# Head rows of K and Q stacked by way of DRAM instead of by ScalarE moves, in a two-layer cross-attention kernel

## The chip, the cores and the metric

The kernel runs on one core of a Trainium2 chip. The metric is the device time of one execution in microseconds (us).

## What is computed

Sixteen samples, each with `x` and a context `ctx_2048`, both 256 x 512. Two layers follow each other:

```
# layer 0, per sample: a non-local block without softmax
g, theta, phi = conv1x1(ctx), conv1x1(x), conv1x1(ctx)
y   = ((theta^T phi) / N) g^T
x1  = batchnorm(conv1x1(y)) + x
# layer 1: attention with 16 heads of 32
a       = layernorm(ctx) * gamma + beta
Q, K, V = x1 Wq^T, a Wk^T, a Wv^T
attn    = softmax(mask(Q K^T / sqrt(32)))
out     = x1 + tanh(gate) * (attn V) Wo^T
```

The result must be right to nearly float32. TensorE multiplies in a rounded format, so every operand is split in a high part (rounded) and a low part (the rest), and a product is made of high*high, high*low and low*high.

## The kernel before

**Stages and turns.** Samples are pipelined. `turn(cb, nb, pb)` attends sample `cb` (transposed scores, exp, values, output product), projects sample `nb` (layer 0, then K, Q, V and a first pass over its scores, which finds row maxima) and prepares sample `pb` (phi, g, theta, layer norm). There are 17 turns: `turn(None, 0, 1)`, called turn 0 here, `turn(0, 1, 2)`, a hardware loop over 13 turns, `turn(14, 15, None)` and `turn(15, None, None)`. So 15 turns have both a current and a next sample. Each engine has its own program with the turns written out by hand; semaphores tie them (`after`, L71).

**The stacks.** For a head, the score product wants the three passes at once, so its operands are stacked on partitions: `kst` holds for each of 16 heads rows 0 to 31 = K high, 32 to 63 = K high again, 64 to 95 = K low, row 96 the mask, rows 97 and 98 ones; `qst` holds rows 0 to 31 = Q high, 32 to 63 = Q low, 64 to 95 = Q high again, then rows for the ones and the maxima. A matmul over 97 or 99 rows is then the whole exact product of a head. K and Q come out of projection as `ks` and `qs` (`qs` is a view of the tile `gp`, and has that name in the trace): 128 partitions = 4 heads x 32, part 0 high, part 1 low, 4 groups of 256 columns. Stacking therefore moves rows of other partitions to partitions 0 to 31, 32 to 63 and 64 to 95.

**How it is stacked before.** The work is done by halves of 8 heads (256 KB for one part of one half).

- ScalarE evacuates the high part (`high`, L526), VectorE makes the low part from it (`low`, L736).
- ScalarE copies the high part to rows 0 to 31: `move` (L536 to L542), four `activation` copies of 32 x 512 for each half of K and of Q, 16 a turn.
- SyncE fills the low rows with four DMAs of 64 KB each (`low_rows`, L255) and repeats the high rows with one DMA of 256 KB inside the stack tile (`high_again`, L262), once the moves are done.
- The mask row is one more DMA a half (L269), which first waits until the current sample's transposed scores of that half have read the old stack.

All transfers of a half count up one semaphore, `half_in[half]`, by `HALF_IN`, 11 transfers of 16. TensorE's `scores(n)` (L1042) waits for it at n = 0 and n = 8:

```
if n % 8 == 0:
    after(pe, half_in[n // 8], nb, HALF_IN)
```

**What sets the order.** Queues run in program order. SyncE's is the one that matters here; its `turn` (L308) is, in the loop, the context load, `stack_k` of half 0, the repeat of K's high rows, the load of `xin`, `stack_q` of half 0, `stack_k` of half 1, its repeat, `stack_q` of half 1, four rows of maxima, the output store. A DMA that has to wait holds up all behind it. On TensorE the transposed scores of the current sample (L1079, `kst` and `qst` of the old sample) alternate with the projections; `scores(0)` comes after the fourth tile of Q, four matmuls of V and one `attend`, and `scores(8)` some 8 us later, between V's and the output product's matmuls. In turn 0 there is no current sample, and SyncE issues both halves of K first.

Of the kernel before, what the change touches and what calls it, by code (L numbers as in the profile page):

```python
# [12 lines left out]
P = 128  # L13
# [22 lines left out]
def two_layer_cross_attention(  # L36
# [19 lines left out]
    with ExitStack() as ctx:  # L56
# [83 lines left out]
        o32 = a32  # L140
        x1T = xs[:, :, :].rearrange("p a (k t) -> p a k t", k=KN)
# [39 lines left out]
        HALF_IN = (2 * 5 + 1) * 16  # L181
        x_in, c_in = sem("x_in", 16), sem("c_in", 16)
        half_in = [sem(f"half{i}_in", HALF_IN) for i in range(2)]
        k_moved = [sem(f"k_moved{i}", 4) for i in range(2)]
        q_moved = [sem(f"q_moved{i}", 4) for i in range(2)]
# [52 lines left out]
        def _(sp):  # L238
# [11 lines left out]
            def low_rows(s, half, dst, low, row, done):  # L250

                after_plain(sp, done, s, half + 1)
                d = dst[:, :, :].rearrange("p (f j g) t -> p f j g t", f=2, j=4)
                for j in range(4):
                    sp.dma_start(d[row:row + DH, half, j, :, :].bitcast(F32),  # L255
                                 low[DH * j:DH * j + DH, 2 * half:2 * half + 2, :].bitcast(F32)
                                 ).then_inc(half_in[half][0], 16)

            def high_again(s, half, dst, row, moved):

                after_plain(sp, moved[half], s, 4)
                sp.dma_start(dst[row:row + DH, 8 * half:8 * half + 8, :].bitcast(F32),  # L262
                             dst[0:DH, 8 * half:8 * half + 8, :].bitcast(F32)).then_inc(half_in[half][0], 16)

            def stack_k(s, half):
# [6 lines left out]
                low_rows(s, half, kst, ks[:, 1, :, :], 2 * DH, KL_done)  # L272

            def stack_q(s, half):
                low_rows(s, half, qst, qs[:, 1, :, :], DH, QL_done)
                high_again(s, half, qst, 2 * DH, q_moved)
# [31 lines left out]
            def turn(cb, nb, pb):  # L308
                if pb is not None and cb is not None:
                    load_c(pb)  # L310
                if nb is not None:
                    stack_k(nb, 0)
                    if cb is None:
                        stack_k(nb, 1)
                    high_again(nb, 0, kst, DH, k_moved)
                    if pb is not None and cb is not None:
                        load_x(pb)
# [5 lines left out]
                    high_again(nb, 1, kst, DH, k_moved)  # L323
                    stack_q(nb, 1)

# [116 lines left out]
        def _(act):  # L442
# [61 lines left out]
            def turn(cb, nb, pb):  # L504
# [31 lines left out]
                def move(dst, src, half, j, done, moved):  # L536

                    after(act, ST_full, nb, 8 * half - 8)
                    after(act, done, nb, half + 1)
# [35 lines left out]
                for k in range(8, 12):  # L575
                    exp(k)
                    if projects:
                        k_move(0, k - 8)
# [703 lines left out]
```

## Time and profile before

| | |
|---|---|
| runs, us | 771.47, 772.63, 772.22; median 772.22 |
| profiled execution, us | 771.48 |
| its span, first to last instruction, us | 769.6 |
| mean granted TensorE clock | 0.995 |
| busy: TensorE / weight loads / VectorE / ScalarE / GpSimd | 98% / 83% / 76% / 67% / 46% |
| moved by DMA | 64.7 MB, mean 84 GB/s |
| share of the chain that ended last | TensorE 91%, VectorE 3%, DMA 2% |

Busy shares are of the span. A matmul is counted as busy until its modelled end, so a full row for TensorE says that it never ran dry, not that it is at its peak. The DMA share is the mean busy share of 16 DMA engines; in a short window it can pass 1, since a packet counts where it starts. The chain is followed back from the last instruction, each step to what released it.

### The profile page before, as it was taken

What the parts mean: (1) busy time and instruction counts of PE and PEld (TensorE: products, weight loads), DVE (VectorE), ACT (ScalarE), POOL (GpSimd) and SP (SyncE); (2) the same over time, 40 slices, a digit from 0 to 9 for tenths busy, and PEclk for the clock granted to TensorE, in tenths of its full rate; (3) what the DMA queues carried; (4) which work ended last, traced back from release to release, by engine and by line L of the source; (5) the groups of instructions that cost most, each with busy time, mean ns of one, the idle gap of its engine ahead of it and who ended that gap; (6) DMA issues with size and microseconds to landing.
All of it is one profiled execution on the core that took longest, in us unless ns stands there. A gap on an engine that the chain in (4) does not pass through costs nothing.

```text
span 769.6 us, 17826 instructions
## 1 busy us (share of the span) xinstructions
PE 752.9 (98%) x6024; PEld 642.4 (83%) x6024; DVE 587.5 (76%) x1016; ACT 517.6 (67%) x870; POOL 355.6 (46%) x363
## 2 busy tenths in 40 slices
PE   6988999999999999999999999999999999999998
PEld 6877888888889888888888889888888888889875
DVE  7667777867878687777968778787787968787686
ACT  5576867667585766867667585776758677586733
POOL 4354455445445453455455445553444545445501
PEclk9999999999999999999999999999999999999999
DMA  8341513224141332413224142322513134150221
GB/s 272 93 114 41 127 57 87 54 69 123 56 110 49 94 79 69 123 56 89 49 74 118 56 123 61 85 63 69 123 56 96 43 88 105 63 130 30 58 56 56
DMA packets 33686, 64.73 MB, mean 84 GB/s; under 512 B 7410, under 2 KB 9090, under 8 KB 31618
## 3 DMA queue, kind: packets, MB, share of 16 engines
q1 hardware_dynamic: 33666, 64.46, 30.8%
q8 instruction: 12, 0.20, 0.1%
q14 instruction: 8, 0.07, 0.0%
HBM read 21.90 MB, written 8.40 MB: 39 GB/s over the span
## 4 chain that ended last, share of the span: by engine, by line
PE 91%; DVE 3%; DMA 2%; ACT 1%; SPq 1%; issue 1%; ACTq 0%; DVEq 0%
PE D L916 23%; PE C L916 22%; PE E L916 11%; PE ST L1079 8%; PE PV L1103 8%; PE ST L1042 5%; PE PV L1113 3%; PE D L1042 3%; PE PV L975 2%; PE C L1000 2%; PE D L925 2%; DMA qst<-qst 1%; SPq L255 1%; PE PV L1056 1%; ACT kst L541 1%
## 5 line engine op out<-in xcount | busy, mean ns | idle before, releaser
L420 POOL TENSOR_TENSOR pts<-pt 128x256 f32<-128x256 f32 x240 | 174.9, 742 | 216.8 <-ACT pt L515 142.6
L515 ACT ACTIVATE pt<-ST 128x512 f32<-128x512 f32 x248 | 138.9, 587 | 106.4 <-PE ST L1079 106.4
L753 DVE RECIPROCAL rec<-PV 128x256 f32<-128x256 f32 x62 | 109.0, 1758 | 26.1 <-PE PV L1113 22.2
L809 DVE TENSOR_REDUCE nmx<-ST 128x2 f32<-128x512 f32 x160 | 106.7, 683 | 11.6 <-PE ST L1042 10.4
L916 PE MATMUL C<-wv,cs 128*128 128x512 f32 x384 | 109.3, 396 | 0.0
L916 PE MATMUL D<-cs,wk 128*128 128x256 f32 x768 | 101.1, 281 | 0.0
L916 PE MATMUL D<-xs,wq 128*128 128x256 f32 x768 | 100.7, 281 | 0.0
L916 PE MATMUL E<-wo,os_ 128*128 128x512 f32 x360 | 99.7, 399 | 0.1
L1079 PE MATMUL ST<-qst,kst 99*128 99x256 f32 x496 | 96.5, 292 | 0.0
L916 PEld LDWEIGHTS D<-cs,wk 128*128 128x128 f32 x768 | 95.0, 188 | 0.2
L916 PEld LDWEIGHTS D<-xs,wq 128*128 128x128 f32 x768 | 94.9, 188 | 0.0
L1079 PEld LDWEIGHTS ST<-qst,kst 99*128 99x128 f32 x496 | 75.2, 190 | 16.2 <-ACT pt L515 7.0
L541 ACT ACTIVATE qst<-gp 32x512 fp32r<-32x512 f32 x128 | 80.7, 630 | 4.1
L541 ACT ACTIVATE kst<-ks 32x512 fp32r<-32x512 f32 x128 | 80.4, 628 | 2.7
L809 DVE TENSOR_REDUCE nmx<-D 128x2 f32<-128x512 f32 x96 | 63.2, 688 | 13.0 <-PE D L1042 13.0
L916 PEld LDWEIGHTS E<-wo,os_ 128*128 128x128 f32 x360 | 62.4, 189 | 9.8 <-DVE res L829 0.4
L916 PEld LDWEIGHTS C<-wv,cs 128*128 128x128 f32 x384 | 64.4, 189 | 6.3
L1042 PE MATMUL ST<-kst,qst 97*128 97x256 f32 x320 | 67.0, 293 | 0.2
L1103 PE MATMUL PV<-pt,vt 128*32 128x256 f32 x992 | 66.4, 385 | 0.0
L399 POOL TENSOR_TENSOR os_<-a,os_ 128x512 fp32r<-128x512 f32 x30 | 38.9, 1297 | 57.1 <-DVE os_ L769 57.1
L1042 PEld LDWEIGHTS ST<-kst,qst 97*128 97x128 f32 x320 | 56.0, 191 | 9.8 <-DVE nmx L809 1.1
L736 DVE TENSOR_TENSOR ks<-D,ks 128x512 fp32r<-128x512 f32 x32 | 22.1, 692 | 50.1 <-ACT ks L526 50.1
(123 smaller groups left out, 1219.2 us busy)
## 6 DMA issues: line engine op xcount, KB each, us to landing
cin<-ctx SPq DMA_DIRECT2D x16, 512.0 KB, 3.7
xin<-x SPq DMA_DIRECT2D x16, 512.0 KB, 4.5
kst<-ks SPq DMA_DIRECT2D x128, 64.0 KB
kst<-kst SPq DMA_DIRECT2D x32, 256.0 KB
qst<-gp SPq DMA_DIRECT2D x128, 64.0 KB
qst<-qst SPq DMA_DIRECT2D x32, 256.0 KB
out<-res SPq DMA_DIRECT2D x15, 512.0 KB, 3.0
pt<-wkT SPq DMA_DIRECT2D x1, 1024.0 KB, 8.0
```

Source lines behind the costliest of these rows:

```text
L399: pool.tensor_tensor(os_[:, 1, 2 * i:2 * i + 2, :], o32[:, 2 * i:2 * i + 2, :], os_[:, 0, 2 * i:2 * i + 2, :].bitcast(F32), ALU.subtract). ...
L420: pool.tensor_tensor(pts[:, k % 4, :], pt[:, k % 8, 0:C], pt[:, k % 8, C:2 * C], ALU.add).then_inc(pts_done[0], 1)
L515: act.activation(pt[:, k % 8, :], TB[k % len(TB)][:, :], ACT.Exp, scale=SCALE).then_inc(exp_done[0], 1)
L541: act.activation(dst[0:DH, n:n + 2, :], src[DH * j:DH * j + DH, 0, 2 * half:2 * half + 2, :].bitcast(F32), ACT.Copy).then_inc(moved[half][ ...
L736: dve.tensor_tensor(dst, bank_[:, :].rearrange("p (a t) -> p a t", a=2), hi.bitcast(F32), ALU.subtract).then_inc(done[0], 1)
L753: dve.reciprocal(rec[:, :], src[:, C:2 * C]).then_inc(rec_done[0], 1)
L809: dve.tensor_reduce(nmx[:, :, n], SB[n][:, :].rearrange("p (a s) -> p a s", a=2), AX.X, ALU.max, negate=True).then_inc(max_done[0], 1)
L916: last = pe.matmul(dst, left(a, k), right(b, k), start=(n == 0), stop=(n == len(jobs) - 1))
L1042: last = pe.matmul(SB[n][:, t * C:(t + 1) * C], qst[0:R_MASK + 1, n, t * P:(t + 1) * P], kst[0:R_MASK + 1, n, :], start=True, stop=True)
L1079: last = pe.matmul(TB[k % len(TB)][:, s * C:(s + 1) * C], kst[0:R_ALL, n, s * P:(s + 1) * P], qst[0:R_ALL, n, :], start=True, stop=True)
L1103: pe.matmul(dst[DH * j:DH * j + DH, 0:C], vt[:, s, DH * h:DH * h + DH], pt[:, (g % 2) * 4 + j, s * C:(s + 1) * C], start=(s == 0), stop=(s ...
L1113: last = pe.matmul(dst[DH * j:DH * j + DH, C:2 * C], ones[:, :], pts[:, j, :], start=True, stop=True)
```

## The change

The moves on ScalarE, the four small DMAs and the repeat go. The high and the low part of a half are each stored whole, 128 rows of 2 KB, to a DRAM buffer (`kb`, `qb`), and three loads bring them back as 32 rows of 4 x 2 KB: high, high again, low. A half now has 7 transfers into the stack, the loads wait for the stores' semaphores (`kH_out` and so on), and a store waits until the stack of the sample before has been loaded. In `turn` on SyncE the stores of K come first, and `load_x` moves ahead of `stack_k` of half 0.

```diff
--- before.py
+++ after.py
@@ -138,6 +138,7 @@
         rstd = sb("rstd", [P, KC])
 
         o32 = a32
+        kb, qb = (nc.dram_tensor(n, (2, 2, P, 2 * C), F32, kind="Internal").ap() for n in ("kb", "qb"))
         x1T = xs[:, :, :].rearrange("p a (k t) -> p a k t", k=KN)
         aT = cs[:, :, :].rearrange("p a (k t) -> p a k t", k=KN)
         xk = xs[:, :, :].rearrange("p a (k n) -> p a k n", k=KC)
@@ -178,11 +179,11 @@
         wwT_done = sem("wwT_done", 0)
         bias_stored = sem("bias_stored", 0)
 
-        HALF_IN = (2 * 5 + 1) * 16
+        HALF_IN = (2 * 3 + 1) * 16
         x_in, c_in = sem("x_in", 16), sem("c_in", 16)
         half_in = [sem(f"half{i}_in", HALF_IN) for i in range(2)]
-        k_moved = [sem(f"k_moved{i}", 4) for i in range(2)]
-        q_moved = [sem(f"q_moved{i}", 4) for i in range(2)]
+        kH_out, kL_out = [sem(f"kH_out{i}", 16) for i in range(2)], [sem(f"kL_out{i}", 16) for i in range(2)]
+        qH_out, qL_out = [sem(f"qH_out{i}", 16) for i in range(2)], [sem(f"qL_out{i}", 16) for i in range(2)]
         mrow_in, stored = sem("mrow_in", 64), sem("stored", 16)
 
         pg_full, th_full, aT_full = sem("pg_full", 2), sem("th_full", 1), sem("aT_full", 2)
@@ -247,20 +248,25 @@
                 after_plain(sp, xL_done, s, 0)
                 sp.dma_start(xin[:, :, :], x[s].rearrange("(k p) n -> p k n", p=P)).then_inc(x_in[0], 16)
 
-            def low_rows(s, half, dst, low, row, done):
-
+            def store_part(s, half, part, src, dst, done, out_):
+
+                after_plain(sp, half_in[half], s, 0)
                 after_plain(sp, done, s, half + 1)
-                d = dst[:, :, :].rearrange("p (f j g) t -> p f j g t", f=2, j=4)
-                for j in range(4):
-                    sp.dma_start(d[row:row + DH, half, j, :, :].bitcast(F32),
-                                 low[DH * j:DH * j + DH, 2 * half:2 * half + 2, :].bitcast(F32)
-                                 ).then_inc(half_in[half][0], 16)
-
-            def high_again(s, half, dst, row, moved):
-
-                after_plain(sp, moved[half], s, 4)
-                sp.dma_start(dst[row:row + DH, 8 * half:8 * half + 8, :].bitcast(F32),
-                             dst[0:DH, 8 * half:8 * half + 8, :].bitcast(F32)).then_inc(half_in[half][0], 16)
+                sp.dma_start(dst[half, part],
+                             src[:, part, 2 * half:2 * half + 2, :].rearrange("p g c -> p (g c)").bitcast(F32)
+                             ).then_inc(out_[half][0], 16)
+
+            def load_rows(half, dst, row, src, part):
+                sp.dma_start(dst[row:row + DH, 8 * half:8 * half + 8, :].rearrange("p (j g) c -> p j (g c)", j=4).bitcast(F32),
+                             src[half, part].rearrange("(j d) c -> d j c", d=DH)).then_inc(half_in[half][0], 16)
+
+            def store_k(s, half):
+                store_part(s, half, 0, ks, kb, KH_done, kH_out)
+                store_part(s, half, 1, ks, kb, KL_done, kL_out)
+
+            def store_q(s, half):
+                store_part(s, half, 0, qs, qb, QH_done, qH_out)
+                store_part(s, half, 1, qs, qb, QL_done, qL_out)
 
             def stack_k(s, half):
                 after_plain(sp, ST_full, s, 8 * half - 8)
@@ -269,11 +275,18 @@
                 sp.dma_start(kst[R_MASK:R_MASK + 1, 8 * half:8 * half + 8, :].bitcast(F32),
                              mask_bias[s].rearrange("(o n) -> o n", o=1).unsqueeze(1).to_broadcast([1, 8, C])
                              ).then_inc(half_in[half][0], 16)
-                low_rows(s, half, kst, ks[:, 1, :, :], 2 * DH, KL_done)
+                after_plain(sp, kH_out[half], s, 16)
+                load_rows(half, kst, 0, kb, 0)
+                load_rows(half, kst, DH, kb, 0)
+                after_plain(sp, kL_out[half], s, 16)
+                load_rows(half, kst, 2 * DH, kb, 1)
 
             def stack_q(s, half):
-                low_rows(s, half, qst, qs[:, 1, :, :], DH, QL_done)
-                high_again(s, half, qst, 2 * DH, q_moved)
+                after_plain(sp, qH_out[half], s, 16)
+                load_rows(half, qst, 0, qb, 0)
+                load_rows(half, qst, 2 * DH, qb, 0)
+                after_plain(sp, qL_out[half], s, 16)
+                load_rows(half, qst, DH, qb, 1)
 
             def load_weight(n):
                 for k0, k1, place in stage[n]:
@@ -309,20 +322,24 @@
                 if pb is not None and cb is not None:
                     load_c(pb)
                 if nb is not None:
-                    stack_k(nb, 0)
+                    store_k(nb, 0)
+                    if cb is None:
+                        stack_k(nb, 0)
+                    store_k(nb, 1)
+                    if pb is not None and cb is not None:
+                        load_x(pb)
                     if cb is None:
                         stack_k(nb, 1)
-                    high_again(nb, 0, kst, DH, k_moved)
-                    if pb is not None and cb is not None:
-                        load_x(pb)
+                    else:
+                        stack_k(nb, 0)
+                    store_q(nb, 0)
                     stack_q(nb, 0)
                     if cb is None:
                         load_x(pb)
                     else:
                         stack_k(nb, 1)
-                    high_again(nb, 1, kst, DH, k_moved)
+                    store_q(nb, 1)
                     stack_q(nb, 1)
-
                     for half in range(2):
                         for a, s in enumerate((mH_done, mL_done)):
                             after_plain(sp, s, nb, half + 1)
@@ -533,17 +550,6 @@
 
                 x1T_high = lambda i: high(x1T_full, CB[i], x1T, i, x1TH_done, th_full, 1)
 
-                def move(dst, src, half, j, done, moved):
-
-                    after(act, ST_full, nb, 8 * half - 8)
-                    after(act, done, nb, half + 1)
-                    n = 8 * half + 2 * j
-                    act.activation(dst[0:DH, n:n + 2, :], src[DH * j:DH * j + DH, 0, 2 * half:2 * half + 2, :].bitcast(F32),
-                                   ACT.Copy).then_inc(moved[half][0], 1)
-
-                k_move = lambda half, j: move(kst, ks, half, j, KH_done, k_moved)
-                q_move = lambda half, j: move(qst, qs, half, j, QH_done, q_moved)
-
                 def values(i):
                     if cb is not None:
                         after(act, PV_full, cb, 4)
@@ -574,25 +580,14 @@
                     k_high(1)
                 for k in range(8, 12):
                     exp(k)
-                    if projects:
-                        k_move(0, k - 8)
                 if projects:
                     q_high(0)
-                    q_move(0, 0)
-                    q_move(0, 1)
                 exp(12)
-                if projects:
-                    q_move(0, 2)
-                    q_move(0, 3)
                 exp(13)
                 exp(14)
                 exp(15)
                 if projects:
                     q_high(1)
-                    for j in range(4):
-                        k_move(1, j)
-                    for j in range(4):
-                        q_move(1, j)
                 if pb is not None and cb is None:
                     c_high(pb)
                 if projects:
```

Two places where the order changes. First SyncE in the turn with current sample 14 and next sample 15, from the mask row of K's half 1 to the last transfer into Q's half 1. Before (L255 low rows, L262 repeat, L269 mask):

```order
98 L269 DMA kst<-mask_bias 1x8x256 [waits ST_full]
99 L255 DMA kst<-ks 32x512 [waits KL_done]
100 L255 DMA kst<-ks 32x512 x3
101 L262 DMA kst<-kst 32x2048 [waits k_moved1]
102 L255 DMA qst<-gp 32x512 [waits QL_done]
103 L255 DMA qst<-gp 32x512 x3
104 L262 DMA qst<-qst 32x2048 [waits q_moved1]
```

And after (L275 mask, L255 store, L260 load):

```order
129 L275 DMA kst<-mask_bias 1x8x256 [waits ST_full]
130 L260 DMA kst<-kb 32x4x512 [waits kH_out1]
131 L260 DMA kst<-kb 32x4x512
132 L260 DMA kst<-kb 32x4x512 [waits kL_out1]
133 L255 DMA qb<-gp 128x512 [waits QH_done,half1_in]
134 L255 DMA qb<-gp 128x512 [waits QL_done,half1_in]
135 L260 DMA qst<-qb 32x4x512 [waits qH_out1]
136 L260 DMA qst<-qb 32x4x512
137 L260 DMA qst<-qb 32x4x512 [waits qL_out1]
```

The waits for ScalarE's moves are gone. Between the store of Q and its first load there is a wait for the store's landing, and the store of Q stands behind the three loads of K.

Second ScalarE in the loop turn, from the evacuation of Q's half 0 to that of half 1 and the moves. Before (L515 exp, L526 evacuation, L541 moves):

```order
123 L526 ACTIVATE gp<-D 128x512 [waits Q_full,M_full]
124 L541 ACTIVATE qst<-gp 32x512 [waits QH_done,ST_full] x2
...
127 L515 ACTIVATE pt<-ST 128x512 [waits ST_full]
128 L541 ACTIVATE qst<-gp 32x512 [waits QH_done,ST_full] x2
...
135 L526 ACTIVATE gp<-D 128x512 [waits Q_full,M_full]
136 L541 ACTIVATE kst<-ks 32x512 [waits KH_done,ST_full] x4
137 L541 ACTIVATE qst<-gp 32x512 [waits QH_done,ST_full] x4
```

After, the same stretch (L532 exp, L543 evacuation, L557 values):

```order
103 L543 ACTIVATE gp<-D 128x512 [waits Q_full,M_full]
...
106 L532 ACTIVATE pt<-ST 128x512 [waits ST_full]
...
112 L532 ACTIVATE pt<-ST 128x512 [waits ST_full]
113 L543 ACTIVATE gp<-D 128x512 [waits Q_full,M_full]
...
115 L557 ACTIVATE vt<-C 128x512 [waits V_full,PV_full]
```

All 16 moves are out of ScalarE's turn; the evacuations and exps keep their order.

## Rows read from the trace of the kernel before

**Rows 1.** The page: engines' busy us and share; DMA share in 40 slices.
```profile
PE 752.9 (98%) x6024; PEld 642.4 (83%) x6024; DVE 587.5 (76%) x1016; ACT 517.6 (67%) x870; POOL 355.6 (46%) x363
...
DMA  8341513224141332413224142322513134150221
```
**Rows 2.** Busy by window, one loop turn: length, engines, clock, DMA share, GB/s.
```profile
229.85:275.70 45.85, 45.85 (x373) 39.33 (x372) 35.74 (x63) 31.89 (x54) 22.17 (x23) 1.00 0.30 81
```
**Rows 3.** Waits: who waited for whom, us in total, times, longest.
```profile
PEld D L1042 <- DMA qst<-qst: 4.1, 6, 2.1
...
PE D L1042 <- DMA qst<-qst: 2.3, 2, 1.9
```
**Rows 4.** Timeline of a loop turn, VectorE and ScalarE: start, us, what.
```profile
397.12 0.69 DVE L736 TENSOR_TENSOR ks<-D,ks 128x512 fp32r<-128x512 f32 x1 [1.99 <-ACT ks L526]
...
402.84 0.60 ACT L526 ACTIVATE gp<-D 128x512 fp32r<-128x512 f32 x1
...
408.70 0.59 ACT L526 ACTIVATE gp<-D 128x512 fp32r<-128x512 f32 x1
```
**Rows 5.** Timeline, SyncE's queue: the same loop turn, and the last stores.
```profile
406.77 0.53 SPq L262 DMA_DIRECT2D qst<-qst  x1
408.31 0.72 SPq L269 DMA_DIRECT2D kst<-mask_bias  x1
...
415.13 0.55 SPq L262 DMA_DIRECT2D qst<-qst  x1
...
766.45 1.04 SPq L338 DMA_DIRECT2D out<-res  x2
```
**Rows 6.** Timeline of the same turn, TensorE's score matmuls.
```profile
407.76 0.41 PE L1079 MATMUL ST<-qst,kst 99*128 99x256 f32 x2
...
410.46 0.50 PE L1042 MATMUL D<-kst,qst 97*128 97x256 f32 x2
...
418.56 0.40 PE L1042 MATMUL D<-kst,qst 97*128 97x256 f32 x2
```
**Rows 7.** The chain that ended last: start, us from issue to landing, transfer.
```profile
0.74 3.35 DMA cin<-ctx
...
46.99 3.63 DMA qst<-qst
...
93.70 2.99 DMA qst<-qst
```
**Rows 8.** Costliest groups: the moves; busy us, mean ns of one.
```profile
L541 ACT ACTIVATE qst<-gp 32x512 fp32r<-32x512 f32 x128 | 80.7, 630 | 4.1
L541 ACT ACTIVATE kst<-ks 32x512 fp32r<-32x512 f32 x128 | 80.4, 628 | 2.7
```
**Rows 9.** DMA issues: count, KB each, us from issue to landing.
```profile
out<-res SPq DMA_DIRECT2D x2, 256.0 KB, 2.0
```
**Rows 10.** Busy by window: `kst<-kst`, the last two stores, 64 KB moves.
```profile
413.00:414.25 1.25, 1.25 (x8) 1.08 (x7) 1.25 (x3) 1.20 (x3) 0.82 (x1) 1.00 0.98 210
767.25:768.85 1.60, 0.00 (x0) 0.00 (x0) 0.00 (x0) 0.00 (x0) 0.00 (x0) 0.84 0.85 328
...
411.50:412.00 0.50, 0.50 (x5) 0.41 (x4) 0.50 (x1) 0.48 (x2) 0.00 (x0) 1.00 0.53 131
```
**Rows 11.** Timeline of turn 0: ScalarE and TensorE.
```profile
30.52 0.60 ACT L526 ACTIVATE ks<-D 128x512 fp32r<-128x512 f32 x1 [3.70 <-PE D L916]
...
50.66 0.74 PE L1042 MATMUL D<-kst,qst 97*128 97x256 f32 x4 [1.91 <-DMA qst<-qst]
...
52.24 2.76 PE L916 MATMUL C<-wpg,cs 128*128 128x256 f32 x12
...
55.12 1.60 PE L916 MATMUL C<-wpg,cs 128*128 128x256 f32 x12
```

## The prediction

> **What bounds the kernel now.** The engine table came first [rows 1]: TensorE is busy 98% of the span, and the DMA digits are mostly 1 to 4. An average over stages decides nothing, so I cut out single turns of the loop. One is 45.85 us long, and TensorE has work in all 45.85 of them, at the full granted clock, while ScalarE works 31.89 [rows 2]. Nothing that is taken from ScalarE can shorten such a turn. What can change it is a wait that TensorE gets. The list of waits [rows 3] shows one that belongs to this change: TensorE waits for `qst<-qst`, the last transfer of a stack, 1.9 us at the most in the PE row and 4.1 us in six cases in the PEld row. The longest of these, 2.1 us, is in turn 0; the five others are 2.0 us together.
>
> So I followed what leads to the two gates, `scores(0)` and `scores(8)`, each of which waits for all DMAs of one half. In the loop turn that I read, ScalarE has the high part of Q's half 0 at 402.84 + 0.60 = 403.44, that of half 1 at 408.70 + 0.59 = 409.29 [rows 4]. SyncE issues the last DMA of half 0 at 406.77 and of half 1 at 415.13, and half 1 of K begins with the mask row at 408.31 [rows 5], since that waits for the transposed score matmul at 407.76. TensorE reaches `scores(0)` at 410.46 and `scores(8)` at 418.56 [rows 6]. With 2.99 us from issue to landing [rows 7] the old DMAs land at 409.8 and 418.1: 0.7 and 0.4 us to spare. The gates are narrow, and the new chains must be laid beside 410.46 and 418.56.
>
> **Prices.** Removed are 256 moves of 630 and 628 ns [rows 8], 10.1 us of ScalarE a turn. In the loop I cost this at nothing: TensorE's own work covers it, and in the reading above no PE wait leads to them but through the stack.
>
> A store takes 256 KB out of 128 rows. The two `out<-res` of the last turn have the same shape: 2.0 us from issue to landing [rows 9]. They ran at 328 GB/s with 0.85 of the engines busy [rows 10], which is 386 GB/s, so 262 KB hold the DMA engines for 0.68 us. The first was issued at 766.45 [rows 5] and traffic begins at 767.25: 0.8 us ahead of the data, so 0.5 behind it.
>
> A load takes 256 KB into 32 rows, and no row shows one out of DRAM. The nearest is `kst<-kst`, also into 32 rows: 210 GB/s at a share of 0.98 is 214 GB/s, so 262 KB hold the engines for 1.22 us [rows 10]; of its 2.99 us from issue to landing, 0.8 are ahead of the data and 1.0 behind. Below that stand 1.06 us (64 KB row moves, 131 GB/s at 0.53) and 0.68 us (the rate of 128 rows); above it, 0.2 us more of fixed time (`cin<-ctx` out of DRAM: 3.35 us for 512 KB [rows 7], less 1.36 of data). I take 1.22, because destination and size are the same and only the source differs.
>
> The Trainium skill (SBUF — State Buffer, section Door 1: The DMA port swizzle) says that a transfer's rate goes by how many of 16 ports its partitions reach, and that the first 32 partitions, or the first 64, reach 8. By it a load into 32 rows gets about half of the full rate whatever its source, so that it speaks against three of them a half; the 214 beside 386 GB/s agree.
>
> The old half of K or of Q put 0.5 MB on the engines, the new one 1.25 MB: 2 x 0.68 + 3 x 1.22 = 5.0 us of all 16 engines. SyncE issues 22 DMAs of the stacks a turn, before and after. What is new on its queue is the wait for a store's landing ahead of the loads: everything behind it, the next store too, stands still meanwhile.
>
> **Half 0 in the loop.** K has time: its second half is done at 397.12 + 0.69 = 397.8 [rows 4]. Two stores, `xin<-x`, the mask and three loads at 0.4 to 0.7 us an issue are out by 401.6, and their data is through by about 404.4. The Q store is issued at 403.5 and lands at 405.5. First load issued at 405.6, data from 406.4 to 406.4 + 3 x 1.22 = 410.1, landed at 411.1. Needed at 410.46: **a wait of 0.6 us**.
>
> **Half 1 in the loop.** The mask at 408.31 holds K's loads until 409.1; the engines are then busy until 410.1, so K's data runs to 413.7. The store of Q's high part, ready at 409.3, stands behind K's loads on SyncE (issued about 411.2) and behind their data: 413.7 to 414.4, landed 414.9. First Q load issued 415.0, data 415.8 to 419.5, landed 420.5. Needed at 418.56, by now 0.6 later: **1.3 us more**. Together 1.9 us in each of the 15 turns that have a current and a next sample: 28.5 us. The 2.0 us of old waits are part of what this replaces: 26.5.
>
> **Turn 0.** Here the four round trips stand in a row. K's high part is there at 30.52 + 0.60 = 31.1 [rows 11]: store landed 33.2, loads' data 34.1 to 37.8. K half 1 is stored behind it, 37.8 to 38.4, landed 38.9; data 39.8 to 43.5. Q half 0: stored by 44.2, landed 44.7, data 45.6 to 49.2. Then `xin<-x`, 512 KB at 386 GB/s, to 50.6; Q half 1 stored by 51.3, landed 51.8, data 52.7 to 56.3, landed 57.3. The old last DMA was issued at 46.99 and landed 3.63 later, at 50.6 [rows 7], and TensorE went on at 50.66 [rows 11]: **6.7 us later**. ScalarE's moves were on the old chain here; their removal is inside this sum.
>
> **Sum.** 26.5 + 6.7 = 33.2 us on the profiled execution's 771.48: 804.7. That execution is 0.74 under the median of the three runs shown, 772.22, so the forecast is 805.
>
> **Its ends.** With 1.06 us a load the same chains give 0.1 + 0.7 us a turn and 5 us in turn 0: 12 - 2 + 5, so 787. With 0.2 us more of fixed time at each chain of loads: 2.4 us a turn and 8 in turn 0, 36 - 2 + 8, so 814.
>
> [...]
>
> **Rivals.** *Loads as fast as 128 rows (faster).* The limit of `kst<-kst` may sit on its reading side, which also has 32 rows; out of DRAM it would be gone. With 0.68 us a load half 0 lands at 409.4. In half 1, K's data runs from 409.95 to 412.0, the store's to 412.7, landed 413.2, Q's from 414.1 to 416.1, landed 417.1. Both are ahead of the gates, and turn 0 ends at 50.8, 0.2 late. The old waits go: 771.5 - 1.8 = 769.7. It decides from about 1.0 us a load down, where half 1 lands before 418.56. For it: no row shows a slow write by itself. Against: the 64 KB moves, whose sources lie in other rows than their destination, are held to 247 GB/s too.
>
> *Half of it (same).* Rows 64 to 95 may be written beside rows 0 to 31, so that three loads cost 2.5 to 3 us. The gates are then just met in the loop, and turn 0 costs 1 to 3 us: 770 to 773.
>
> *The clock (slower still).* After the thin stretch that ends at 50.66 in turn 0, twelve matmuls took 2.76 us, and the same twelve 1.60 just after [rows 11]: a stretch at the lower of the two granted clocks. If the wait of 1.3 us brought one in each turn, at 1.2 us, 18 us come on top: 823. Against: the five short waits after turn 0 brought none, and TensorE is dense on both sides.
>
> *Engines slowed by the traffic.* In the window at a share of 0.98 TensorE is busy throughout at a clock of 1.00 [rows 10]; priced at nothing.
>
> **How the numbers follow.** The forecast with its ends, 787 to 814: 0.76. Fast loads: 0.12. Half of it: 0.08. Clock: 0.04. The range of 776 to 822 holds the first, reaches toward the gates' threshold for loads between 1.0 and 1.06 us, and leaves out some 0.2. A measurement of this kernel can tell about 0.2% (1.5 us) from no change. Faster by more: 0.12; within: 0.08; slower: 0.80.
>
> **What would show it.** Right: PE waits for `qst<-qb` of 0.4 to 0.8 us before `scores(0)` and 1 to 1.6 us before `scores(8)` in every loop turn; a loop turn of about 47.7 us; `scores(8)` of turn 0 near 57; traffic of about 214 GB/s at a full share while loads run; ScalarE near 357 us busy. Wrong: loop turns of 45.85 us, loads near 386 GB/s, or a turn that waits for another engine than the DMA's.

## The result, and the profile after

The changed kernel takes 835.1 us (median of four runs, 833.2 to 836.6) beside 772.4 us before: a ratio of 1.081, 95% interval 1.078 to 1.084, so 63 us slower. The forecast of 805, with a range up to 822, had the direction and the place of the loss, two waits of TensorE a turn for the stack of Q; its size lies above the range: 33 us were expected. The profiled execution took 834.76 us, its span is 832.5.

The page of the kernel after: TensorE and ScalarE busy, DMA share by slice, the chain, the landings.
```profile
PE 766.5 (92%) x6024; PEld 649.8 (78%) x6024; DVE 593.2 (71%) x1016; ACT 367.8 (44%) x614; POOL 353.2 (42%) x363
...
DMA  8561825537272552816356282543727255281621
...
PE 66%; DMA 23%; SPq 6%; DVE 2%; issue 2%; ACT 1%; ACTq 0%; DVEq 0%
...
kb<-ks SPq DMA_DIRECT2D x64, 256.0 KB, 2.1
qb<-gp SPq DMA_DIRECT2D x64, 256.0 KB, 5.2
```
TensorE's share went from 98% to 92% and ScalarE's from 67% to 44% [rows 1]. The chain is now one quarter DMA. The last two lines hold the first surprise: a store of K lands 2.1 us after its issue, as foreseen, and a store of Q, same shape and same target, 5.2 us.

Waits of TensorE:
```profile
PE D L1037 <- DMA qst<-qb: 45.4, 27, 2.8
```
Before there were 2.3 us in two cases [rows 3]. The 45.4 us are most of the 63. How they arise is seen in one turn. SyncE's queue:
```profile
381.81 0.39 SPq L249 DMA_DIRECT2D xin<-x  x1
...
383.31 1.30 SPq L260 DMA_DIRECT2D kst<-kb  x3
386.90 1.06 SPq L255 DMA_DIRECT2D qb<-gp  x2
389.86 1.27 SPq L260 DMA_DIRECT2D qst<-qb  x3
391.69 0.69 SPq L275 DMA_DIRECT2D kst<-mask_bias  x1
392.47 1.34 SPq L260 DMA_DIRECT2D kst<-kb  x3
393.98 0.84 SPq L255 DMA_DIRECT2D qb<-gp  x2
399.60 1.27 SPq L260 DMA_DIRECT2D qst<-qb  x3
```
TensorE in the same turn: the last transposed scores ahead, `scores(0)`, `scores(8)`.
```profile
391.12 0.41 PE L1074 MATMUL ST<-qst,kst 99*128 99x256 f32 x2
...
395.48 0.51 PE L1037 MATMUL D<-kst,qst 97*128 97x256 f32 x2 [1.58 <-DMA qst<-qb]
...
405.14 0.50 PE L1037 MATMUL D<-kst,qst 97*128 97x256 f32 x2 [1.39 <-DMA qst<-qb]
```
Read backwards: `scores(8)` waits for loads issued at 399.60, which waited 4.8 us for a store whose issue had ended at 394.82; that store stood on the DMA engines behind three loads of K, and these behind three of Q. The mask at 391.69 and that of before at 408.31 [rows 5] are the same instruction, so times of this turn are 16.6 us below those of the turn read before. `scores(0)` to `scores(8)` is 9.66 us here and was 8.10 [rows 6]; ahead of `scores(0)` there are 4.36 us from the last transposed scores (they were 2.70). The turn loses 1.66 + 1.56 = 3.2 us to waits, where 1.9 were forecast.

Busy by window in that turn: K's loads of half 0, still running 0.6 to 1.1 us after Q's store is issued at 386.90; Q's first stores and their end; a stretch of loads; half 1 from its first data to its last.
```profile
387.50:388.00 0.50, 0.50 (x9) 0.37 (x11) 0.50 (x2) 0.00 (x0) 0.00 (x0) 1.00 1.07 229
388.50:389.00 0.50, 0.50 (x16) 0.29 (x12) 0.47 (x4) 0.14 (x1) 0.00 (x0) 1.00 1.05 397
389.00:389.50 0.50, 0.50 (x11) 0.13 (x2) 0.43 (x5) 0.00 (x0) 0.00 (x0) 1.00 0.76 291
395.50:396.00 0.50, 0.50 (x3) 0.50 (x4) 0.47 (x2) 0.00 (x0) 0.00 (x0) 1.00 1.07 201
391.50:404.00 12.50, 10.67 (x71) 7.88 (x69) 8.90 (x13) 3.54 (x6) 3.59 (x5) 1.00 0.93 223
```
Stores run near 400 GB/s and loads into 32 rows near 200, both at a full share. The last row is 12.5 us long at a mean share of 0.93: the engines stop only for the landing of Q's store.

The loop turn is read off SyncE's queue: `xin` is loaded once a turn, and these two issues are 11 turns apart.
```profile
134.31 0.40 SPq L249 DMA_DIRECT2D xin<-x  x1
...
677.49 0.39 SPq L249 DMA_DIRECT2D xin<-x  x1
```
(677.49 - 134.31) / 11 = 49.4 us against 45.85 [rows 2]: 3.5 us a turn.

Turn 0: `scores(0)` and `scores(8)`, and the twelve matmuls that began at 55.12 before [rows 11]; then the busy row around them.
```profile
52.09 1.19 PE L1037 MATMUL D<-kst,qst 97*128 97x256 f32 x4 [6.85 <-issue]
58.89 1.22 PE L1037 MATMUL D<-kst,qst 97*128 97x256 f32 x4 [2.66 <-DMA qst<-qb]
...
64.11 1.59 PE L911 MATMUL C<-wpg,cs 128*128 128x256 f32 x12
```
```profile
50.50:64.00 13.50, 9.25 (x40) 8.64 (x41) 8.09 (x14) 3.51 (x5) 6.86 (x2) 0.50 0.45 135
446.00:450.00 4.00, 4.00 (x15) 3.34 (x15) 1.91 (x4) 0.60 (x1) 1.94 (x2) 0.57 0.78 212
```
Turn 0 is 58.89 - 50.66 = 8.2 us late at `scores(8)`, and 9.0 at the twelve matmuls, where the clock is now at its lower level (1.2 GHz) for 13.5 us, against 3.4 us in the kernel before. The second row is one of six later stretches at that level, of 3.4 us each; the kernel before has none in these turns. So 9 us are turn 0's and 15 x 3.5 = 52.5 us those of the other turns, 61.5 of the 62.9 by which the span grew.

### The profile page after: what moved, and what is told of

It is laid out like the page before. It is cut to its first block, busy times and chain, and to the rows that moved or that the text cites. A ratio compares the mean times of both kernels' runs of the same rounds, so it can differ in the third digit from the quotient of the medians.

```text
span 832.5 us, 17554 instructions
## 1 busy us (share of the span) xinstructions
PE 766.5 (92%) x6024; PEld 649.8 (78%) x6024; DVE 593.2 (71%) x1016; ACT 367.8 (44%) x614; POOL 353.2 (42%) x363
## 3 DMA queue, kind: packets, MB, share of 16 engines
q1 hardware_dynamic: 64386, 114.80, 48.9%
## 4 chain that ended last, share of the span: by engine, by line
PE 66%; DMA 23%; SPq 6%; DVE 2%; issue 2%; ACT 1%; ACTq 0%; DVEq 0%
PE D L911 17%; PE C L911 15%; DMA qb<-gp 12%; PE E L911 9%; DMA qst<-qb 8%; PE ST L1074 6%; PE PV L1098 4%; SPq L260 4%; PE ST L1037 3%; PE D L1037 2%; PE PV L1108 2%; PE PV L970 2%; PE D L920 2%; PE C L995 1%; SPq L275 1%
## 5 line engine op out<-in xcount | busy, mean ns | idle before, releaser
L532 ACT ACTIVATE pt<-ST 128x512 f32<-128x512 f32 x248 | 141.4, 599 | 169.4 <-PE ST L1074 169.4
L748 DVE RECIPROCAL rec<-PV 128x256 f32<-128x256 f32 x62 | 109.0, 1758 | 27.7 <-PE PV L1108 22.4
L911 PE MATMUL C<-wv,cs 128*128 128x512 f32 x384 | 114.2, 410 | 0.0
L804 DVE TENSOR_REDUCE nmx<-D 128x2 f32<-128x512 f32 x96 | 64.9, 690 | 47.9 <-PE D L1037 47.7
L1037 PE MATMUL D<-kst,qst 97*128 97x256 f32 x192 | 42.8, 309 | 52.3 <-DMA qst<-qb 45.4
L1037 PEld LDWEIGHTS D<-kst,qst 97*128 97x128 f32 x192 | 35.0, 198 | 71.1 <-DMA qst<-qb 42.0
L911 PEld LDWEIGHTS C<-wv,cs 128*128 128x128 f32 x384 | 67.3, 197 | 6.7
L1037 PE MATMUL ST<-kst,qst 97*128 97x256 f32 x320 | 70.1, 305 | 0.0
L387 POOL TENSOR_TENSOR cs<-cin,cs 128x1024 fp32r<-128x1024 f32 x15 | 35.6, 2376 | 79.8 <-ACT cs L468 79.8
L1037 PEld LDWEIGHTS ST<-kst,qst 97*128 97x128 f32 x320 | 59.7, 203 | 10.1
```

The source lines that it names most:

```text
L387: pool.tensor_tensor(cs[:, 1, :], cin[:, :, :].rearrange("p k n -> p (k n)"), cs[:, 0, :].bitcast(F32), ALU.subtract).then_inc(cL_done[0], 1)
L532: act.activation(pt[:, k % 8, :], TB[k % len(TB)][:, :], ACT.Exp, scale=SCALE).then_inc(exp_done[0], 1)
L748: dve.reciprocal(rec[:, :], src[:, C:2 * C]).then_inc(rec_done[0], 1)
L804: dve.tensor_reduce(nmx[:, :, n], SB[n][:, :].rearrange("p (a s) -> p a s", a=2), AX.X, ALU.max, negate=True).then_inc(max_done[0], 1)
L911: last = pe.matmul(dst, left(a, k), right(b, k), start=(n == 0), stop=(n == len(jobs) - 1))
L1037: last = pe.matmul(SB[n][:, t * C:(t + 1) * C], qst[0:R_MASK + 1, n, t * P:(t + 1) * P], kst[0:R_MASK + 1, n, :], start=True, stop=True)
```

## The experiments

Ratios are to runs of the kernel before on the same chip, with 95% intervals. A loop turn is read as above.

**e1: the loads by themselves.** Behind the last store of the kernel before, SyncE issues series of four DMAs of 256 KB, each series after the last has landed, with no other work. The stack tiles are free by then.

```diff
+            for n, (tile, half) in enumerate(places):
+                go(into(tile, 0, half), four(n))
+            rest()
...
+                go(tile[32:96, 8 * half:8 * half + 4, :].rearrange("p (j g) c -> p j (g c)", j=2).bitcast(F32),
+                   bb[n].rearrange("(j d) c -> d j c", d=64))
```

> The kernel before, with single transfers of 256 KB added after its last store, series by series, each series waited for before the next begins; its time means nothing. Series: one store of 128 rows; four stores; one load from DRAM into 32 rows; four into rows 0 to 31; four that alternate between rows 0 to 31 and 64 to 95; four into 128 rows; four into rows 0 to 63; four into rows 32 to 95; four copies from 32 rows of the stack to 32 rows; one store and then, after it has landed, one load of what it stored. Theory RATE (a load is held by the number of rows it writes, whatever its source): loads into rows 0 to 31 move at 205 to 220 GB/s, so four take 4.8 to 5.2 us of data, as long as the four copies; 128 rows 380 to 390 GB/s, four in 2.7 us. Rival LATENCY (what costs is the fixed time of a DRAM hop, the data runs at 380 GB/s): four loads into 32 rows in 2.7 us. For rows 0 to 63 and 32 to 95 the rule on ports wants 214 and 386 GB/s. Alternating loads: 214 GB/s if a DMA engine finishes one load before it touches the next, up to 386 if they overlap.

One window for each series of four: stores of 128 rows; loads into rows 0 to 31; rows 0 to 31 and 64 to 95 in turn; 128 rows; rows 0 to 63; rows 32 to 95; copies of 32 rows to 32 rows inside the tile.
```profile
771.00:774.50 3.50, 0.00 (x0) 0.00 (x0) 0.00 (x0) 0.00 (x0) 0.00 (x0) 0.50 0.78 300
777.50:784.00 6.50, 0.00 (x0) 0.00 (x0) 0.00 (x0) 0.00 (x0) 0.00 (x0) 0.50 0.76 161
784.50:790.50 6.00, 0.00 (x0) 0.00 (x0) 0.00 (x0) 0.00 (x0) 0.00 (x0) 0.50 0.75 175
791.00:796.50 5.50, 0.00 (x0) 0.00 (x0) 0.00 (x0) 0.00 (x0) 0.00 (x0) 0.50 0.61 191
797.50:803.50 6.00, 0.00 (x0) 0.00 (x0) 0.00 (x0) 0.00 (x0) 0.00 (x0) 0.50 0.82 175
804.00:810.00 6.00, 0.00 (x0) 0.00 (x0) 0.00 (x0) 0.00 (x0) 0.00 (x0) 0.50 0.56 175
811.00:817.00 6.00, 0.00 (x0) 0.00 (x0) 0.00 (x0) 0.00 (x0) 0.00 (x0) 0.50 0.84 175
```
Length times share, by four, is the time for which one transfer holds all 16 engines: 0.68, 1.24, 1.13, 0.84, 1.23, 0.84 and 1.26 us. So the load's price of 1.22 was right, out of DRAM as inside SBUF. Rows 0 to 63 are no faster than 32 rows, and as many rows from 32 to 95 are as fast as all 128: which rows decides, not how many. The fast series do not fill the engines, though: from 806 to 809 the loads into rows 32 to 95 ran at a share of 0.87 and 298 GB/s, so 0.88 us apart. The Trainium skill (SBUF — State Buffer, section Door 1: The DMA port swizzle) says so of rows 0 to 63, which reach the same 8 of 16 ports as the first 32; the trace agrees. A store followed by a load that waits for it:
```profile
816.64 0.33 SPq L353 DMA_DIRECT2D bb<-cin  x1
818.65 0.33 SPq L353 DMA_DIRECT2D kst<-bb  x1
```
2.0 us, with nothing else on the engines. The store's price was right too. The Trainium skill (DMA: Bandwidth & Descriptors, section Anatomy of one DMA) states, for a DMA that GpSimd issues, a fixed 2.0 us and the bytes at 436 GB/s, an estimated 2.6 us for 256 KB. SyncE issues this one, and the trace has less.

**e2: K by DRAM, Q as before.** `stack_q` with its moves on ScalarE is put back.

```diff
-        HALF_IN = (2 * 3 + 1) * 16
+        HALF_IN = (3 + 5 + 1) * 16
...
             def stack_q(s, half):
-                after_plain(sp, qH_out[half], s, 16)
...
+                low_rows(s, half, qst, qs[:, 1, :, :], DH, QL_done)
+                high_again(s, half, qst, 2 * DH, q_moved)
```

> K by way of DRAM, Q as before with ScalarE's moves and small DMAs: half of the change. K's stores and, in half 0, its loads have nothing waiting for them in the loop; in half 1 ScalarE is rid of four moves (2.6 us) that stood ahead of Q's. RATE: no gate waits in the loop; half 1's last transfer lands some 2 us earlier than in the kernel before, the 2.0 us of old waits go, and turn 0 gains up to 1.9 us: ratio to before 0.994 to 0.999, about 768.5 us. LATENCY or any price that goes with the mere use of DRAM: half of the loss stays, 795 to 805 us. Loss by the traffic as such: 785 to 800.

771.0 us, ratio 0.9987 (0.9976 to 0.9997): K's round trip by itself costs nothing. No matmul of the loop waits for a DMA. The loss comes only once Q takes the round trip too.

**e3: the loads thinned.** Each load of the loop fetches a quarter of its bytes; three quarters of the reloaded K and Q are left out there.

```diff
+                if thin:
+                    sp.dma_start(dst[row:row + DH, 8 * half:8 * half + 2, :].rearrange("p g c -> p (g c)").bitcast(F32),
+                                 src[half, part][0:DH, :]).then_inc(half_in[half][0], 16)
+                    return
```

> The whole change, but in the loop's 13 turns every load brings 64 KB (a quarter of the columns, 32 rows of 2 KB) in place of 256 KB, with the same number of stores, loads, waits and issues: the other columns of the stack keep old data, so this leaves out three quarters of the reloaded K and Q. RATE: three loads hold the engines for about 1 us in place of 3.7, both gates are met, and the loop turns fall to 45.9 to 46.3 us: 785 to 792 us in all, what is left being turn 0 and the two turns outside the loop. LATENCY: hops and issues are all there, so 2 us a turn or more of the loss stay: 815 or above.

786.1 us, ratio 1.018 (1.017 to 1.020), and a loop turn of 45.85 us exactly: same DMAs, same waits for stores, fewer bytes, no loss. What is left is turn 0 and the two turns outside the loop.

**e4: the order of the queue**, in turns with a current sample, at two places: K's loads of half 0 go ahead of K's stores of half 1 and of `xin`, and the store of Q's half 1 goes ahead of K's loads of half 1, whose mask stays. Turn 0 keeps its order.

```diff
                     store_k(nb, 0)
-                    if cb is None:
-                        stack_k(nb, 0)
+                    stack_k(nb, 0)
                     store_k(nb, 1)
...
-                    else:
-                        stack_k(nb, 0)
...
                     else:
-                        stack_k(nb, 1)
-                    store_q(nb, 1)
+                        stack_k(nb, 1, rows=False)
+                        store_q(nb, 1)
+                        stack_k(nb, 1, mask=False)
                     stack_q(nb, 1)
```

> The whole change with another order on SyncE: in each turn K's half 0 is loaded before K's half 1 is stored and before xin is loaded; in half 1 the mask row goes first, then the stores of Q, then the three loads of K. No byte more or less. RATE with queueing: Q's store of half 0 no longer finds the engines busy (0.9 us less before scores(0)) and Q's store of half 1 no longer waits behind 3.7 us of K's loads, so its landing is hidden behind them (0.6 us less): 1.5 us less in each of 15 turns, 810 to 815 us. If the engines' total work decides alone: 830 or above. If the order on the queue is the whole cause: under 785.

798.8 us, ratio 1.036 (1.034 to 1.038), a loop turn of 47.0. SyncE's queue:
```profile
372.69 1.04 SPq L255 DMA_DIRECT2D qb<-gp  x2
374.77 1.27 SPq L260 DMA_DIRECT2D qst<-qb  x3
377.47 0.71 SPq L277 DMA_DIRECT2D kst<-mask_bias  x1
378.54 1.06 SPq L255 DMA_DIRECT2D qb<-gp  x2
379.71 1.35 SPq L260 DMA_DIRECT2D kst<-kb  x3
381.16 1.33 SPq L260 DMA_DIRECT2D qst<-qb  x3
```
In half 0 the loads follow the store by 2.1 us (2.96 in the change), in half 1 by 2.6 (5.6 in the change): the second store lands while K's loads are being issued. The order of the queue alone gives back 36 us of 63, more than the 20 to 25 expected. Up to 9 of the 36 are the six stretches at the lower clock behind turn 0, which e4 does not have (about 1.5 us each, as worked out under the clock below). How the rest splits between the two places was not measured.

**e5: Q by DRAM, K as before.** The counterpart of e2.

```diff
             def stack_k(s, half):
...
-                after_plain(sp, kH_out[half], s, 16)
-                load_rows(half, kst, 0, kb, 0)
...
+                low_rows(s, half, kst, ks[:, 1, :, :], 2 * DH, KL_done)
```

> Q goes by DRAM as in the change, K is stacked as before (four moves on ScalarE, four small DMAs and one repeat a half). Theory (each turn pays for Q's own round trip at the end of a half: a store's landing, three slow loads in a row): the waits of the loop mostly stay, about 0.5 us before scores(0), since nothing of K's loads holds the engines any more, and 1.2 us before scores(8); turn 0 ends about 3 us late. 772.1 - 2 + 15 x 1.7 + 3 = 799 us, 794 to 804. Rival (the amount of traffic decides, and K's round trip shares the loss evenly): half of the 63 us, 803 us, with waits of 1.6 us a turn and turn 0 4.5 us late. Rival (K's loads are what makes Q late): the loop's waits are under 0.5 us a turn, 775 to 782 us.

851.7 us, ratio 1.104 (1.102 to 1.107): none of the theories. Q alone costs 17 us more than K and Q together. SyncE's queue shows why:
```profile
392.90 0.51 SPq L275 DMA_DIRECT2D kst<-kst  x1
393.65 0.39 SPq L249 DMA_DIRECT2D xin<-x  x1
394.24 1.03 SPq L255 DMA_DIRECT2D qb<-gp  x2
398.64 1.27 SPq L260 DMA_DIRECT2D qst<-qb  x3
```
K's repeat waits for ScalarE's moves, so that it and `xin` (512 KB) are issued directly ahead of Q's store, and Q's loads come 4.4 us after the store's issue. The clock has a part in it too: the mean granted clock is 0.964, 0.977 in the change, and behind turn 0 there are twelve stretches at the lower level where the change has six, up to 9 of the 17 us. The queue made a new theory: a store pays for what was issued ahead of it.

**e10: the change with `xin` thin.** It reads only 16 KB of x a turn in the loop; the rest is left stale.

```diff
+                    sp.dma_start(xin[0:4, :, :], x[s, 0:8, :].rearrange("(k p) n -> p k n", p=4)).then_inc(x_in[0], 16)
```

> The change, with the load of xin in the hardware loop cut to 16 KB; it leaves out reading x there, so that the samples of the loop are computed on stale rows. Theory (half 0 slipped because xin and K's loads still held the engines when Q's store was issued, and its 0.9 to 1.1 us was carried on through half 1): 1.36 us of engine time go from ahead of the store, half 0 is 1.0 us earlier and so is all behind it, the loop turn falls from 49.4 to 48.2 to 48.5 us, 816 to 822 us. Rival (xin's data is through before the store is issued, and the store is slow by itself): 833 to 835 us.

816.7 us, ratio 1.057 (1.055 to 1.060), loop turn 48.3:
```profile
380.91 1.06 SPq L258 DMA_DIRECT2D qb<-gp  x2
383.19 1.27 SPq L263 DMA_DIRECT2D qst<-qb  x3
```
2.3 us from store to loads, in place of 2.96 in the change. A transfer that belongs to another part of the kernel was worth 18 us. About half of that is the clock: no stretch at the lower level is left behind turn 0, where the change has six, up to 9 us.

**e11: e5 with `xin` thin**, by the same edit.

> e5 (Q alone by DRAM) with the same cut of xin, which leaves out reading x in the loop. In e5 SyncE issues xin directly ahead of Q's two stores, at 393.65 and 394.24 us, and the loads only at 398.64, so 4.4 us after the stores, and a loop turn is 50.75 us. Theory (a store's bytes stand on the engines behind whatever was issued ahead of it): the loads follow the stores after about 3.0 us, the wait before scores(0) falls from 3.1 to 1.7 us, and the stretch at half the clock behind it goes too; loop turn 48.9 to 49.4 us, 822 to 832 us. Rival (the store of Q is slow whatever is ahead): 848 to 852 us.

827.5 us, ratio 1.070 (1.067 to 1.073), loop turn 48.9 in place of 50.7:
```profile
384.48 0.29 SPq L252 DMA_DIRECT2D xin<-x  x1
384.97 1.05 SPq L258 DMA_DIRECT2D qb<-gp  x2
387.44 1.27 SPq L263 DMA_DIRECT2D qst<-qb  x3
```
2.5 us from store to loads in place of 4.4, and four stretches at the lower clock behind turn 0 in place of twelve, up to 12 of the 24 us gained. In both kernels the store lands sooner with less ahead of it.

**e6: two loads a half.** High and low rows lie side by side in DRAM, and one load of 512 KB fills rows 32 to 95.

```diff
-        kb, qb = (nc.dram_tensor(n, (2, 2, P, 2 * C), F32, kind="Internal").ap() for n in ("kb", "qb"))
+        kb, qb = (nc.dram_tensor(n, (2, P, 2, 2 * C), F32, kind="Internal").ap() for n in ("kb", "qb"))
...
+                    rows = src[half].rearrange("p a c -> (p a) c").rearrange("(j q) c -> q j c", q=n)
```

> The change, with high and low rows side by side in the DRAM buffer and in rows 32 to 95 of the stack, so that one load of 512 KB into 64 rows takes the place of two loads of 256 KB into 32 rows; a half is then loaded by two DMAs. Stores, bytes, waits for the stores and the order of SyncE's queue stay. Theory (the rate into 32 rows, 1.24 us a load against 0.84 us for 256 KB into rows 32 to 95, is the main term): three loads of 3.7 us of engine time become 1.24 + 1.68 = 2.9. Q's half 1 has 0.8 us less of its own and 0.8 less of K's ahead of it, so the waits of a turn fall from 3.2 to about 1.6 us, and turn 0 is 3 to 4 us less late: 835 - 15 x 1.6 - 3.5 = 807, and 5 us less where stretches at half the clock go too: 800 to 808 us. Rival (the stops decide: waits for landings, fixed times and issues): a turn's waits fall by 0.5 us at the most, 825 us or more.

823.8 us, ratio 1.067 (1.064 to 1.070): short of the theory. Q's two loads of half 1 in three windows:
```profile
394.00:395.00 1.00, 1.00 (x8) 0.87 (x7) 0.96 (x3) 0.00 (x0) 0.00 (x0) 1.00 0.79 242
395.00:396.00 1.00, 1.00 (x6) 0.81 (x5) 0.57 (x1) 0.42 (x1) 0.00 (x0) 1.00 0.33 94
396.00:397.50 1.50, 1.19 (x7) 0.67 (x5) 0.69 (x1) 1.50 (x3) 0.78 (x1) 1.00 0.79 300
```
They hold the engines for 2.3 us and take 3.5, with a gap between them.

**e9: e6 with its 512 KB load cut in two.**

```diff
+                w = 2 if both else 4
+                for a in range(0, 4, w):
+                    sp.dma_start(place[:, a:a + w, :], rows[:, a:a + w, :]).then_inc(half_in[half][0], 16)
```

> e6 with its load of 512 KB into rows 32 to 95 cut in two of 256 KB, so that a half has three loads of 256 KB as in the change, one into rows 0 to 31 and two into rows 32 to 95. In e6 the engines stood at shares of 0.34 to 0.72 between its two loads, and the loop turn was 48.8 us against the change's 49.4. Theory (the rate into the rows is the term; e6 lost it again in gaps of its own): loads at 1.24 + 2 x 0.84 = 2.9 us of engine time a half without gaps, waits of a turn 0.8 to 1.6 us in place of 3.2, a loop turn of 47.0 to 47.8 us, 800 to 810 us. Rival (the engine time of the loads is not what bounds the chain, but issues and landings): a loop turn of 48.6 us or more, 820 us or more.

805.6 us, ratio 1.043 (1.041 to 1.045), loop turn 48.0. The time is the theory's, the loop turn just above it. The same number of loads of the same size as in the change, but two of three into other rows and from another layout in DRAM, is worth 29 us. Up to 6 of them are the clock, with two stretches behind turn 0 in place of six.

**e7 and e12: e6 and e9 with e4's order.**

> The two loads a half of e6, with the order of e4 on SyncE's queue (the store of Q's half 1 ahead of K's loads of half 1). Theory (the two causes add): e4 has 1.1 us of waits a turn left, and 1.6 us of engine time go out of half 1's chain, so no wait for qst<-qb is left in the loop, loop turns are 45.9 us, and what stays is turn 0, 4 to 6 us late: 772.1 - 2 + 5 = 775, 774 to 779 us. Rival (each hides the other: with the order mended the chain of landings bounds, not the loads): 0.5 to 1 us a turn stays, 785 to 795 us.

> e9's three loads (one into rows 0 to 31, two into rows 32 to 95) with e4's order (the store of Q's half 1 ahead of K's loads of half 1). Theory (two separate causes): e9 has 2.5 us of loop turn left over 45.85 and e4 took 2.3 us out of it; the loop turn is 45.85 to 46.3 us, no more than e7's 46.2, and what is left over the kernel before is turn 0 and the two turns outside the loop, some 9 us: 778 to 784 us. Rival (e7's 46.2 is a floor of the landings, and cutting its load gains nothing): 786 us or more.

e7: 786.7 us, ratio 1.020 (1.017 to 1.023), loop turn 46.2, so the loop turn is 0.3 us above the 45.9 of the theory, and the time, 12 us above the theory's, is in the rival's range: turn 0 and the turns outside the loop cost more than the 5 us put down for them. e12: 783.6 us, ratio 1.013 (1.011 to 1.015). Two `xin` issues of e12, three turns apart:
```profile
458.28 0.40 SPq L249 DMA_DIRECT2D xin<-x  x1
...
595.83 0.40 SPq L249 DMA_DIRECT2D xin<-x  x1
```
45.85 us a turn: in these turns, and in the two that follow, the round trip of both K and Q is free. It is so only late in the loop: the first of the ten turns ahead of 595.83 takes 47.9 us and the next six 45.9 to 46.7, so that the mean of the ten is 46.3, no better than e7's 46.2. Turn 0 keeps most of its loss, 6.5 of 8.2 us at `scores(8)`:
```profile
57.13 1.22 PE L1047 MATMUL D<-kst,qst 97*128 97x256 f32 x4 [2.88 <-DMA qst<-qb]
```

**e8: K by DRAM except in turn 0.** e2 with `stack_k` as before in turn 0 and, so that the semaphores' counts agree, high rows in two DMAs of 128 KB.

```diff
+                if is_first(s):
+                    return low_rows(s, half, kst, ks[:, 1, :, :], 2 * DH, KL_done)
```

> K goes by DRAM in every turn but turn 0, which stacks K and Q as before; Q is stacked as before throughout. So that the counts of the semaphores agree, the two loads of high rows are two DMAs of 128 KB each. Theory (e2 gained the old waits of the loop, 2.0 us, and gave 1.6 us of them back in turn 0): turn 0 is as before and the loop has no waits on DMA, 769.8 to 770.6 us. Rival (e2's millisecond fraction was chance, and the old waits of the loop cost nothing): 772.1 us, as before.

770.7 us, ratio 0.9988 (0.9977 to 0.9998). It does not stand out from e2. Both loops turn in 45.85 us; the gain is about 1 us, at the limit of what can be told, where the theory said 2.

## Why the prediction fell short, step by step

- **What bounds the kernel; ScalarE's moves at nothing.** Right. ScalarE fell to 367.8 us busy (357 were forecast), and TensorE gained nothing by it. e2 and e8 show the most that the old waits were worth, about 1 us; the sum took off 2.0.
- **Prices of a load and of a store.** Right: 1.24 and 2.0 us in e1. The "loads as fast as 128 rows" rival is out for rows 0 to 31. Rows 32 to 95, taken as one range, would have been that fast, which the rival did not name.
- **Half 0, a wait of 0.6 us.** It was 1.66. The step that failed is "the Q store is issued at 403.5 and lands at 405.5": it gave the store, alone, an empty set of engines. The store took 2.96 us to land. Its issue (386.90, so 403.5 in the other turn) came as forecast, and so, within some 0.2 us, did the end of K's data, 404.4: at 387.50 to 388.00 the engines still move 229 GB/s, the rate of loads, and afterwards near 400, the rate of stores. What was missing is the second store, of the low part, issued behind the first: the windows show the engines at work for both until after 389.0, some 1.36 us in place of the 0.68 of one, and the loads follow at 389.86. The hops of half 1 and of turn 0 leave it out in the same way, though the prediction's total of 5.0 us for a half counts two stores. How much it costs depends on what stands ahead: with 512 KB less, Q's loads follow the store after 2.3 us (e10) and 2.5 (e11), and after 2.1 in e4, with K's loads and `xin` out of the way. So a pair on idle engines costs hardly more than one store, and a pair behind other traffic lands late and together. No run stored one part alone, so that the two causes are not priced apart.
- **Half 1, 1.3 us more.** It was 1.56 more, with the slip of half 0 in it, since the engines stay full from half 0's loads to half 1's store: Q's loads were issued 1.3 us later than the forecast has them, of which half 0's slip is 1.0. The landing behind K's loads came as described: 5.6 us from store to loads, and 2.6 in e4, which takes 2.4 us off the loop turn with both of its moves.
- **Turn 0, 6.7 us.** It was 8.2, and 9.0 with the longer stretch at the lower clock. Q's stores come as pairs here too, and the chain slips at both: Q's first loads are issued at 45.85, where the forecast has the store landed at 44.7, and the last ones at 53.92, where it has 51.8. Loads into faster rows hardly shorten it. From K's first store to `scores(8)` it is 27.9 us in the change, 27.0 in e4 with the same turn 0, 27.7 in e6, 26.9 in e9 and 26.1 in e12. Q's second pair of stores, with `xin` ahead, is issued at 47.7 and lands 6.3 us later in the change, and 6.2 in e9.
- **The clock.** Set aside as a rival in every turn, and it did not come in every turn; but six stretches came. Without one, `scores(0)` to the fifth pair of score matmuls takes 399.57 - 395.48 = 4.1 us; with one, in the turn of the row at 446.00, it takes 5.6. Six times 1.5 are 9 us, in part hidden, as the next wait is then shorter.
- **The sum.** Forecast 28.5 us of waits less 2.0, plus 6.7. Measured 52.5 in the 15 turns, plus 9. The waits of a turn (3.2 in the turn read, in place of 1.9) are the mis-sized term, 20 of the 30 us that were missing; the clock and turn 0 are most of the rest.
- **Half of it (same).** Rows 64 to 95 beside rows 0 to 31 gave 1.13 us a load in e1, so 3.4 for three, not 2.5 to 3. In this kernel it is the same: from 400.5 to 404.5 three loads of Q hold the engines at a mean share of 0.84, 3.4 us.

Open: why e6 and e9 leave gaps at the engines (a share of 0.6 to 0.8 while loads run; e1's loads into the same rows also stayed under a full share, at 0.87), and why turn 0 gains so little from them. Moving `xin` by itself to another place on the queue was not tried, nor a store of one part alone.

## What to carry to other kernels

A chain store, landing, load cost here, beyond the store's own 2.0 us, what stood on the DMA engines ahead of the store and beside it: lay all transfers of the queue, each store of a pair too, on one time line before pricing a round trip, and put stores ahead of loads that are not urgent. Here K, ready early in the turn, goes by DRAM for nothing, while Q, whose old stack landed 0.4 to 0.7 us before its gates, has no room for a delay. Compare the rows of a tile by their rate: in e1 a load of 256 KB into rows 32 to 95 holds the engines for 0.84 us, one into rows 0 to 63 for 1.23.

## What the runs showed of the hardware

- A short wait can bring a stretch of 3.4 us at the lower clock, and its length alone does not decide: in the change the turn with 1.91 us of idle time ahead of `scores(0)` at 445.00 got one, and the turns with 2.39 us at 99.24 and 1.58 at 395.48 did not.
- Two stores issued 0.5 us apart behind busy engines land late: the first of the pair in half 0 took 2.96 us. The first of a pair on idle engines took 2.1 (e4), and a single one in e1 2.0.
- One DMA of 512 KB into 64 rows left the engines at a share of 0.33 for 1 us between two loads; two DMAs of 256 KB in its place gained 18 us of 823.8.
